# A fused attention, feed-forward and routing kernel: context blocks ahead of small transposes, rows placed a step later, the last routing group split, x over ScalarE's queue

## What was changed

TensorE issues all six context blocks of a step before the small transposes, then one third of the scores, and only then the products that need the small transposes; ScalarE copies block 5 ahead of the small transposes. The six placing operations of a choice are cut in two: the three for the weights stay at the end of the step, the three for the rows come in the next step. The last choice of four tiles becomes one of three tiles, a step earlier, and one of one tile. The scatters of tiles 8 to 14 move to earlier steps. The first two tiles of x are loaded over ScalarE's queue right after their memset; TensorE, ScalarE and GpSimd wait at first for the constants alone; ScalarE runs an Exp before its first copy; and the scaling of the mask moves from VectorE's start into the third step of the first loop.

```diff
@@ block.sync: only the constants signal w_k; x 0 and 1 and the mask leave their places
-            for i in range(U):
+            for i in range(2, U):
                 load_x(i)
-            sp.wait_ge(mk_sc, 1)
-            nc.sync.dma_start(mask_dram, mask_sc.rearrange("b c p -> b (c p)")).then_inc(mk_out, 16)
-
+            nc.sync.dma_start(mask_in, a["mask_Bx1xS2_fk0"].rearrange("b o s -> b (o s)")).then_inc(mk_in, 16)
             for i in range(U, T):
                 load_x(i)
+                if i == U:
+                    sp.wait_ge(mk_sc, 1)
+                    nc.sync.dma_start(mask_dram, mask_sc.rearrange("b c p -> b (c p)")).then_inc(mk_out, 16)
@@ block.scalar
-            act.wait_ge(w_a, W_A)
+            act.wait_ge(pads, 1)
+            for i in range(2):
+                for b in range(2):
+                    nc.scalar.dma_start(t128[0][HALF * b:HALF * b + N, i, :],
+                                        a["x"][2 * i + b:2 * i + b + 1, :, :].rearrange("b n c -> (b n) c")
+                                        ).then_inc(x_ld[i], 16)
+            act.wait_ge(pads, 2)
+            nc.scalar.activation(act_nudge[:], minus_half[:], ACT.Exp)
+            act.wait_ge(w_k, 16)
@@ block.tensor, fused(s)
                 if live(t):
-                    for n in range(1, 4):
+                    for n in range(1, 6):
                         context(t, n)
...
                 if live(t):
-                    for n in range(4, 6):
-                        context(t, n)
+                    pe.wait_ge(TR["act"], s + 1)
+                    wait(pe, YS["p"], d)
+                    pe.wait_ge(XS["ctA"], 4 * t + 3)
+                    scores(XS, there[:, X0T, :], t, 0)
...
                 if live(t):
-                    pe.wait_ge(TR["act"], s + 1)
-                    wait(pe, YS["p"], d)
-                    pe.wait_ge(XS["ctA"], 4 * t + 3)
-                    scores(XS, there[:, X0T, :], t, 0)
                     pe.wait_ge(XS["ctD"], 2 * t + 2)
                     scores(XS, there[:, X0T, :], t, 1)
                 ...
+                    if s == T + 2:
+                        counting(3)
                 ...
                 if s == T + 3:
-                    for n in range(EX + 4, EX + 10):
+                    for n in range(EX + 4, EX + 8):
                         moe(n)
-                    counting(e // QT)
-                    for n in range(EX + 10, 3 * EX):
+                    counting(4)
+                    for n in range(EX + 8, 3 * EX):
                         moe(n)
@@ block.scalar, fused(s)
                     copy_context(t, 3)
+                    copy_context(t, 5)
                 if s <= T + 1:
...
-                if live(t):
-                    copy_context(t, 5)
@@ block.vector, step_a(r, u)
+                if isinstance(r, int) and r == 0 and u == 2:
+                    dve.wait_ge(mk_in, 16)
+                    nc.vector.tensor_scalar(mask_sc, mask_in.rearrange("b (p c) -> b c p", c=SC), NEG / SCALE_X, None,
+                                            ALU.mult).then_inc(mk_sc, 1)
@@ routing groups
+        CHOICES = [(0, 4), (4, 4), (8, 4), (12, 3), (15, 1)]
+        CLOSES = {first + width - 1: g for g, (first, width) in enumerate(CHOICES)}
@@ block.vector, fused(s)
-                if s == T + 3:
-                    choose(e // QT)
+                if s in (T + 2, T + 3):
+                    choose(CLOSES[e])
...
-                if live(e) and e % QT == QT - 1 and s < T + 3:
-                    choose(e // QT)
+                if e in CLOSES and e < 3 * QT:
+                    choose(CLOSES[e])
+                if e - 1 in CLOSES and e <= 3 * QT:
+                    place_rows(CLOSES[e - 1])
+                if s in (T + 2, T + 3):
+                    read_number(CLOSES[e])
+                    difference(CLOSES[e])
...
+                if s in (T + 2, T + 3):
+                    place_rows(CLOSES[e])
...
-                if live(e) and e % QT == QT - 1:
-                    place_rows(e // QT)
+                if e in CLOSES and e < 3 * QT:
+                    difference(CLOSES[e])
@@ block.gpsimd, fused(s)
+                if s in (T, T + 1):
+                    scatter([8 + 2 * (s - T)])
...
+                if s in (T, T + 1):
+                    scatter([9 + 2 * (s - T)])
+                if s == T + 2:
+                    scatter(range(12, 15))
+                if s == T + 3:
+                    scatter([15])
             for s in STEPS:
                 fused(s)
-            scatter(range(T - QT, T))
```

More of the change, by code:

```diff
@@ L171, in program @@
         hm = kc[:, K_HM:K_HM + HG]
-        w_a, w_c, w_dn, w_gt, w_up = sems("w", "a c down gate up")
+        w_k, w_a, w_c, w_dn, w_gt, w_up = sems("w", "constants a c down gate up")
         mk_in, mk_sc, mk_out, pads, setup = sems("s", "mask_loaded mask_scaled mask_stored pads setup")
@@ L253, in program, with choice_of @@
         RN = 20
+        CHOICES = [(0, 4), (4, 4), (8, 4), (12, 3), (15, 1)]
+        CLOSES = {first + width - 1: g for g, (first, width) in enumerate(CHOICES)}
+        def choice_of(t):
+            return next(g for g, (first, width) in enumerate(CHOICES) if first <= t < first + width)
         ES = group("e", "w1 xt xT g u si h dn ix y nu ex w c1 c2 x")
@@ L259, in program @@
         qz, QZ = sem("quant"), 6
-        W_A, W_C, Z_ALL = 16 * 7, 16 * 26, 16 * (T // U + 2)
+        W_A, W_C, Z_ALL = 16 * 6, 16 * 26, 16 * (T // U + 2)
         STEPS = range(-1, T + 4)
@@ L265, in _ @@
         def _(sp):
-            nc.sync.dma_start(kc[:], consts).then_inc(w_a, 16)
+            nc.sync.dma_start(kc[:], consts).then_inc(w_k, 16)
             nc.sync.dma_start(qkv_w[:], a["L0_attn_qkv_w"]).then_inc(w_a, 16)
@@ L273, in _ @@
                 nc.sync.dma_start(rows[:, n, :], v.partition_broadcast(128)).then_inc(w_a, 16)
-            nc.sync.dma_start(mask_in, a["mask_Bx1xS2_fk0"].rearrange("b o s -> b (o s)")).then_inc(mk_in, 16)
             sp.wait_ge(pads, 1)
@@ L382, in _ @@
         def _(pool):
-            nc.gpsimd.memset(t128[0][:, 0:U, :], 0.0)
+            nc.gpsimd.memset(t128[0][:, 0:U, :], 0.0).then_inc(pads, 1)
             nc.gpsimd.memset(minus_half[:], -0.5)
@@ L394, in inverse_root @@
                 nc.gpsimd.tensor_tensor(rstd[:, v:v + 1], vare[:, v:v + 1], minus_half[:], ALU.pow).then_inc(s_rs, 1)
-            pool.wait_ge(w_a, W_A)
+            pool.wait_ge(pads, 2)
+            pool.wait_ge(w_k, 16)
             for k in range(TOP):
@@ L408, in _ @@
             last.then_inc(setup, 1)
+            pool.wait_ge(w_a, W_A)
             def step_a(r, u):
@@ L431, in scatter @@
                 for t in tiles:
-                    pool.wait_ge(RS["dv"], RN * (t // QT + 1) + 17)
+                    pool.wait_ge(RS["dv"], RN * (choice_of(t) + 1) + 20)
                     pool.wait_ge(RS["x2"], t + 1)
@@ L446, in fused @@
                     nc.gpsimd.tensor_tensor(lnb[c % 2], X3, rows[:, R_LNB, :], ALU.add).then_inc(CS["lb"], 1)
[L447 to L450, removed]
+                if s == QT + 4:
+                    pool.wait_ge(RS["zero"], Z_ALL)
+                if QT <= e < 3 * QT:
+                    scatter([e - QT])
+                if s in (T, T + 1):
+                    scatter([8 + 2 * (s - T)])
                 if live(x):
@@ L493, in _ @@
         def _(pe):
-            pe.wait_ge(w_a, W_A)
+            pe.wait_ge(w_k, 16)
             xin, obuf = t128[0], t128[1]
@@ L511, in step_a @@
                     pe.wait_ge(a_xT, j + 1)
+                    if isinstance(j, int) and j == 0:
+                        pe.wait_ge(w_a, W_A)
                     wait(pe, a_oT, i - 4)
@@ L632, in counting @@
             def counting(g):
+                w = CHOICES[g][1]
                 pe.wait_ge(RS["dv"], RN * (g + 1) + 13)
[L634 to L637, removed]
+                nc.tensor.matmul(P_NUM[:, 0:w * EX], kc[:, K_LT:K_LT + 128], picked[:, 0:w].rearrange("p t e -> p (t e)"), start=True, stop=False)
+                nc.tensor.matmul(P_NUM[:, 0:w * EX], ones[:], before[:, 0:w, :].rearrange("p t e -> p (t e)"), start=False, stop=True)
+                nc.tensor.matmul(P_NUM[:, QT * EX:], ones[:], before[:, w, :], start=True, stop=True).then_inc(RS["pf"], 1)
             def fused(s):
@@ L642, in fused @@
                 here, there = tr[s % 2], tr[(s - 1) % 2]
-                route_now = live(e) and e % QT == QT - 1
+                route_now = e in CLOSES and e < 3 * QT
                 if s < 0:
@@ L707, in fused @@
                         pe.wait_ge(RS["lb"], e + 1)
-                    for third in range(2):
+                    for third in range(2 if live(c) else 3):
                         values_of(YS, x, third)
+                    if s == T + 2:
+                        counting(3)
                 if live(c):
@@ L714, in fused @@
                     nc.tensor.transpose(P_X3T, X3, ident).then_inc(CS["xt"], 1)
-                if live(x):
```

(79 more changed lines are left out.)

## What the kernel has to compute

```python
x = LN(x + attn(x))                    # x: 32 x 56 x 128, 16 heads of 8
x = LN(x + xattn(x, ctx, ctx, mask))   # ctx: 32 x 1500 x 128, softmax
x = LN(x + ffn_fp8(x))                 # 128 -> 128, quantised input
x = LN(x + attn_mlp(x))                # q, k, v by two-layer gelu, masked scores, LN
x = LN(x + xattn(x @ Wq, ctx @ Wk, ctx @ Wv))
logits = x @ wg.T + bg                 # 8 experts
weights = softmax(top-2 of logits)
out = sum_e (silu(x @ Wgate[e].T) * (x @ Wup[e].T)) @ Wdown[e].T * weights[e]
x = LN(x + out)
```

## The kernel as it stood

| | before |
|---|---|
| time, median of 3 (range) | 713.8 us (713.07 to 713.85) |
| profiled execution: its time, its span | 716.39 us, 714.5 us |
| granted clock, mean | 0.914 |
| PE / DVE / ACT / POOL busy | 81% / 58% / 49% / 27% |
| memset of x's tiles ends | 1.24 us |
| fused steps 4 to 6 (189.7 to 260.2 us) | 23.5 us each, clock 1.00 |
| the next one (260.2 to 285.4 us) | 25.2 us, clock 0.91 |
| the step with the second choice (285.4 to 312.3 us) | 26.9 us, clock 0.94 |
| ScalarE's copies of a context block, of the small transposes | 0.59 us, 0.49 us |
| end of the small transposes in one such step | 236.55 us |
| table of blocks written | 568.03 us |
| expert blocks | from 576.57 us |

### Its profile

One profiled execution on the slowest core, in us unless ns is written; L12 is line 12 of the kernel. 1 busy time (PEld: TensorE's weight loads), 2 busy tenths in 40 slices (PEclk: granted clock), 3 DMA queues, 4 the chain that ended last, 5 costly groups with the idle time before them and its releaser, 6 DMA issues.

```text
span 714.5 us, 15259 instructions
## 1 busy us (share of the span) xinstructions
PE 578.8 (81%) x5231; PEld 447.8 (63%) x5232; DVE 414.3 (58%) x1280; ACT 348.8 (49%) x690; POOL 191.5 (27%) x365
## 2 busy tenths in 40 slices
PE   3799787768889889988998988899767569999900
PEld 2566565555667566756766756666636469999900
DVE  2799773444565566666456847657532624444465
ACT  1565452346366536527545644665342636656400
POOL 4032221110221122032232223222321513444432
PEclk9999998999999999989999999999877879999955
DMA  4399931111055225405414523550044011111032
GB/s 130 113 292 266 210 82 44 44 44 32 13 130 130 77 55 130 114 24 130 124 43 110 138 79 65 132 138 8 6 129 126 31 42 53 44 48 48 27 117 60
DMA packets 32395, 64.84 MB, mean 91 GB/s; under 512 B 5816, under 2 KB 18880, under 8 KB 32336
## 3 DMA queue, kind: packets, MB, share of 16 engines
q1 hardware_dynamic: 28176, 58.73, 33.1%
q0 software_dynamic: 2144, 4.41, 1.9%
q10 hardware_dynamic: 2016, 0.92, 0.4%
HBM read 50.34 MB, written 13.70 MB: 90 GB/s over the span
## 4 chain that ended last, share of the span: by engine, by line
PE 63%; DVE 10%; issue 9%; POOL 7%; DMA 5%; ACT 3%; SPq 1%; POOLq 0%; DVEq 0%; ACTq 0%
PE ps L603 13%; PE ps L616 12%; PE ps L830 9%; PE ps L598 4%; PE ps L837 4%; DMA t<-in_x 4%; PE ps L591 4%; POOL rstd L428 3%; PE ps L720 2%; PE ps L552 1%; PE ps L532 1%; PE ps L506 1%; DVE ctxT L1113 1%; POOL rstd L394 1%; PE ps L745 1%
## 5 line engine op out<-in xcount | busy, mean ns | idle before, releaser
L428 POOL TENSOR_TENSOR rstd<-vare,minus_half 128x1 f32<-128x1 f32 x80 | 44.1, 552 | 302.4 <-DVE vare L1101 301.5
L616 PE MATMUL ps<-ring,PT 125*64 125x128 f32 x1536 | 100.2, 284 | 0.3 <-DVE route L1186 0.3
L603 PE MATMUL ps<-ctxT,t 128*64 128x500 f32 x384 | 96.3, 626 | 0.6 <-ACT qbias L891 0.6
L616 PEld LDWEIGHTS ps<-ring,PT 125*64 125x64 f32 x1536 | 88.6, 142 | 11.9 <-issue 8.0
L830 PE MATMUL ps<-ctxT 128*128 128x128 f32 x560 | 70.2, 280 | 0.0
L830 PEld LDWEIGHTS ps<-ctxT 128*128 128x128 f32 x560 | 67.2, 196 | 0.1
L598 PEld LDWEIGHTS ps<-kc,P 128*125 128x125 f32 x384 | 47.5, 195 | 23.5 <-issue 15.3
L598 PE MATMUL ps<-kc,P 128*125 128x128 f32 x384 | 56.6, 293 | 6.7 <-ACT P L944 5.6
L591 PE MATMUL ps<-kc,ring 125*128 125x125 f32 x384 | 57.6, 302 | 5.4 <-DVE ctxT L1113 3.3
L891 ACT ACTIVATE PT<-ps 125x512 f32<-125x512 f32 x64 | 38.1, 597 | 43.1 <-PE ps L598 40.6
L1000 ACT ACTIVATE ctxT<-ring 128x512 f32 x70 | 40.1, 621 | 33.2 <-PE ps L830 32.1
(11 more groups left out here) (229 smaller groups left out, 1127.5 us busy)
## 6 DMA issues: line engine op xcount, KB each, us to landing
ring<-in_ctx SPq DMA_DIRECT2D x16, 1344.0 KB
P<-mask_scaled SPq DMA_DIRECT2D x32, 375.0 KB, 5.6
routed<-zeros SPq DMA_DIRECT2D x4, 1935.0 KB, 15.8
ring<-in_ctx SPq DMA_DIRECT2D x16, 156.0 KB
ctxT<-routed SPq DMA_DIRECT2D x35, 64.5 KB, 1.8
wdown<-in_L_ffn_Wdown SPq DMA_DIRECT2D x4, 512.0 KB, 3.8
ctxT<-expert_out SPq DMA_DIRECT2D x16, 128.0 KB
t<-in_x SPq DMA_DIRECT2D x32, 28.0 KB
```

The source lines that it names most:

```text
L428: nc.gpsimd.tensor_tensor(rstd[:, v:v + 1], vare[:, v:v + 1], minus_half[:], ALU.pow).then_inc(LN[k]["rs"], 1)
L603: m = nc.tensor.matmul(ps[HALF * b:HALF * (b + 1), third, 0:4 * SP], q[:, HALF * b:HALF * (b + 1)], ctxT[:, t % RINGT, b, 4 * SP * third:4 ...
L616: m = nc.tensor.matmul(P_PV[HALF * b:HALF * (b + 1), :], PT[0:SP, c, HALF * b:HALF * (b + 1)], ctx_in[t % RING][0:SP, SC * b + c, :], star ...
```

## Expected

The prediction priced four places, with the fused steps at full clock: 713.8 - 3.5 (start) + 7 (fused steps) - 2 (routing) - 5.5 (tail) = 709.8 us. It predicted 709.5 us, range 703 to 716 us.

## On the chip

New time over old: 1.0198, so slower.

The changed kernel takes 725.6 us (median of 4 executions, 723.1 to 727.0) against 713.4 us (4 executions, 711.0 to 713.9): 1.0198 of the time before, 95% interval 1.0157 to 1.0239. It is about 2% slower, and the time lies above the forecast range of 703 to 716 us. Its profiled execution took 726.6 us, with a span of 724.7 us.

A forecast was written before the change was run, and what follows sets the result against it.

The forecast's parts named there:

- The start: Before the first projection: x loaded earlier and ScalarE's table loaded meanwhile, about 3.5 us less, expected to last.
- The fused steps: Small transposes moved behind the context blocks: about 0.45 us more in each of 15 steps, 7 us more.
- the likeliest case: The sum of start, fused steps, routing and tail: 709.8 us; faster was given 0.70.
- The way to the other side: Fused steps: idle before the fifth block grows to 2.2 us, clock falls in five more steps, 718 us; slower 0.18.
- The routing: Three of six placing operations leave a choosing step's end: about 0.6 us in each of three steps, 2 us less.
- The tail: Before the first expert block: six scatters go earlier, the table of blocks becomes the limit, 5.5 us less.

## Afterwards

### Why the prediction was wrong

The main cause of the loss is TensorE's clock. With all six context blocks ahead of the small transposes, TensorE has nothing to do for 2.3 us in each fused step, until VectorE has copied the second block; before, the small transposes broke this stretch after 1.3 us. In the new step of 24.2 us the granted clock then fell to its lower level, 1.2 GHz, for part of 11 in 12 steps, against 6 in 12 before; the mean granted clock over these twelve steps was 0.92 against 0.96, and the low ones without a choice took 25.6 to 27.1 us. Filling the stretch with 18 products that nothing reads held the clock at 1.00 in all twelve steps and brought 725.6 us down to 706.6 us. The rest of the loss, 0.66 us in each step at full clock, is the order itself.

Point by point:

- **The start: forecast 3.5 us less, and lasting.** Right. The first projection went from 10.54 to 6.94 us; the small weight loads release it, as forecast. At the end of the first loop the two traces are 5.1 us apart, but that is in part chance: the four profiled kernels with the old start reach this point at 113.6 to 114.9 us and the four with the new start at 109.3 to 112.6 us, 3.7 us apart in the mean. ScalarE's table load, 1.28 us on the path before, now runs while x is under way. The Trainium skill ("ScalarE: Activation LUTs", section "What ACT_TABLE_LOAD costs") gives about 1,283 ns for this instruction, and the trace agrees.
- **The fused steps: forecast 0.45 us more in each of 15, 7 us in all, at full clock.** This is the step that failed. That the fifth block would still wait for VectorE's copy of the second, and that moving the small transposes behind the blocks would turn idle time into path, was right. Its size was 0.66 us (24.16 against 23.50 us at clock 1.00), 8 us over twelve steps. What the sum lacked was the clock. A fused step had been priced from one at full clock, although half of the steps before already ran below it. Over twelve of these steps the trace has 17.7 us more; 8 us are the order, less 1 us won in the two of them that hold a choice, and the other 10 to 11 us are the lower clock.
- **The way to the other side: the idle stretch grows to 2.2 us and the clock falls in more steps, 718 us.** This was the right mechanism, left out of the likeliest case and priced too low: "five more such steps" at 1.7 us each, where five more steps fell as forecast but each low step cost 1.4 to 3.0 us, on top of an order that cost 0.66 us and not 0.45 us. The forecast range, 703 to 716 us, didn't hold the 718 us of its own rival.
- **The routing: forecast 2 us less.** Too much. At full clock a choosing step took 2.0 us more than a plain one before (25.54 against 23.50 us) and 1.5 us more after (25.02 against 23.50 us, with the old order put back), so about 0.5 us in such a step, where 0.6 to 0.7 us was forecast.
- **The tail: forecast 5.5 us less.** From the fifth context block of the last full step to the first expert block it was 5.4 us less, 84.9 against 90.3 us. The mechanism was right: the last scatter started at 572.14 us before, four scatters after the table of blocks was written, and the expert blocks waited for it; now the scatters end first and the table is the limit. That the number fits so well is in part luck. The table was to come 2 us earlier, but in the changed kernel it ends as late after that block as before (81.9 against 81.8 us). With the old order put back it ends after 79.6 us, 2.2 us earlier, and the whole stretch takes 82.5 us, 7.8 us less: a larger gain, of which the new order took some 2.4 us back.

What the runs show of the cause, and what stays open: the new order put into the kernel before, with nothing else, gives 733.8 us against 711.0 us for the kernel before beside it; taken out of the changed kernel it gives 701.0 us. So the order is the whole loss, and the rest of the change is worth 10 us. In steps of 24.2 us the idle stretch is needed: halved to 1.33 us by 9 useless products, it gives 703.7 us, with one low step in twelve. But it isn't enough: the same 2.3 us in the kernel before, made by one more wait, gave 715.5 us, with 6 of 12 steps low and a mean granted clock of 0.97 over the twelve, not lower than the 0.96 of the kernel before. When three useless products behind it stretched that kernel's step from 23.85 to 24.2 us, 10 of 12 steps were low (in the slowest of its four executions, 737.7 us) and it took 732.0 us, with the order of before. So what follows the idle stretch need not be the new order. That the length of the step sets, together with the idle stretch, how often the clock falls fits all these runs, but it was changed only together with the products that fill it, and a longer step isn't worse in itself: with 1.3 us idle, steps of 24.2 us were low once in twelve and steps of 23.5 us six times. Why 24.2 us is so much worse than 23.85 us at 2.3 us idle wasn't settled; that the repeat of the steps falls in and out of time with whatever sets the clock fits these runs, but it is only argued. The Trainium skill ("TensorE: Matmul & The Clock Gate", section "HAM oscillation — how this bites in real kernels") describes a matmul kernel in which TensorE waits in every tile, long enough for the clock to drop, so that the transition is paid in every tile and not once. The trace of the changed kernel shows the same repeat, in 11 steps of 12; the kernel with the wait added has as long a wait in every step and lost only 4.5 us.

### What to carry to other kernels

Before work is moved out of a wait of TensorE, ask what the idle stretch becomes once it is whole, and whether the granted clock already falls in steps of this kind; if it does, price the step at both clock levels and put the clock into the sum, not among the rivals. Small pieces of work that stand in a wait cost nothing there, and moving them out can cost more than their own time: here three short transposes, 0.35 us of work, left a stretch of 2.3 us idle and made the step 0.66 us longer, and the two together cost over 20 us. The wait made whole without the new order cost 4.5 us. A few useless products in the stretch are a cheap test. When half of the steps are low, a change of a third of a microsecond in each can move the time by 2%, so measure such a change and don't add it up.

### What the runs showed of the hardware

- The clock fell in steps whose longest idle stretch of TensorE was only 2.3 us, and before the change in steps with one of 1.3 us.
- At an equal idle stretch of 2.3 us, three products that made each step 0.33 us longer raised the low steps from 6 to 10 of 12 and the time from 715.5 to 732.0 us.
- At an equal idle stretch of 1.3 us it went the other way: 6 low steps of 12 at 23.5 us a step (before the change), 1 of 12 at 24.2 us (the changed kernel with nine useless products).
- Eighteen useless products per step (2.13 us of TensorE's time each step) took 19 us off the changed kernel, and nine took off some 22 us.
